# Two cross-attention layers on one core: later writes of split keys, maxima's rows loaded ahead of the key stacks, an earlier last output product

## The diff under test

- The step that writes a chunk of split keys to DRAM was `read k` in SyncE's part too; it is now a step `write k` of its own, put into the list three score tiles later, or before the next stack or key product.
- `stack u + 2` was put into the list on entering unit u. Now it comes behind `turn m u` and its rows' loads. Maxima of a unit are only planned once its stack is in the list, and the scores of a unit wait in the plan for `turn m` while other work goes on, where before all the unit's maxima were forced first.
- At the start, all chunks of the context are loaded ahead of Wq, both key products of sequence 0 run ahead of the fold of q, stack 0 is put right behind them, and the value products of sequence 0 are background work of unit 0 and no longer a loop ahead of the main one with 44 maxima.
- The turn of `att` comes in two parts (three blocks of 128 columns, then one). For the last sequence the first part is turned after unit 6 of 8, and the product with Wo becomes background work, of which 6 of 8 pieces need the first part only.
- Normalisation: bo is added to x by GpSimd earlier; VectorE subtracts the mean and multiplies by ln_g while ScalarE takes the root, then multiplies by 1/std and adds ln_b in one operation, where GpSimd did two. The plan counts these operations, and puts one in after every second score.

```diff
     def step(self, *name):
+        if name[0] == "stack":
+            self.write_keys(None)
         self.steps.append(name)
+
+    def write_keys(self, now):
+        while self.writes and (now is None or self.writes[0][0] <= now):
+            self.steps.append(self.writes.pop(0)[1])
...
                 self.step("read k", name[1], c)
+                self.writes.append((self.now + 3, ("write k", name[1], c)))
...
-                self.slow += [("variance", b), ("root", b), ("inverse", b)]
+                self.slow += [("variance", b), ("root", b)]
+                self.slow += [("centre", b, r) for r in range(self.QT)] + [("inverse", b)]
...
-        return unit < self.UNITS and unit <= self.at_unit + ahead and ("turn q", unit) in self.emitted and \
+        return unit < self.UNITS and unit <= min(self.stacked, self.at_unit + ahead) and ("turn q", unit) in self.emitted and \
...
         self.ring(*name)
+        if kind == "turn m" and self.next_stack == name[1] + 2:
+            self.load_stack()
...
+            z, at = divmod(name[1], self.UB)
+            final = z == 2 * self.B - 1
+            parts = {self.UB - 3: (0,) if final else (), self.UB - 1: (1,) if final else (0, 1)}.get(at, ())
+            for part in parts:
+                self.step("bias att", z, part)
+                self.turns += [(self.vector_free + 800, "turn att", z, q, part) for q in range(self.QT)]
...
         self.product("k", 0, 0)
+        self.product("k", 0, 1)
+        self.flush()
+        self.step("stack", 0)
         self.fold("q")
...
-        self.product("k", 0, 1)
-        self.flush()
-        self.step("stack", 0)
         self.product("q", 1)
...
-        ahead = [(("v", 0, g), p) for g in range(len(self.groups)) for p in range(self.pieces(("v", 0, g)))]
-        while sum(self.max_at) < self.CHUNKS + self.LEAD:
-            self.maximum(1)
-            self.maximum(0)
-            for _ in range(4):
-                if ahead and self.piece(*ahead.pop(0)):
-                    break
-            self.ready_turns(self.vector_free)
-        assert not ahead
-        self.flush()
         self.fold("o")
...
+        todo += [(3, 0, ("v", 0, g)) for g in v]
+        self.budget = 16000.0
...
+        todo.append((UNITS * NT, (UNITS - 3) * NT, ("o", 2 * B - 1)))
...
-            self.step("stack", u + 2)
+            self.next_stack = u + 2
+            if ("turn m", u) in self.emitted:
+                self.load_stack()
...
-        for half in (1, 0):
-            while self.max_at[half] < self.CHUNKS // 2 * (u + 1):
-                self.maximum(half)
-        self.need("turn m", u)
+    def load_stack(self):
+        self.step("stack", self.next_stack)
+        self.stacked, self.next_stack = self.next_stack, None
...
+        self.write_keys(s)
...
+            turned = s >= total or ("turn m", u) in self.emitted
+            entry = None if turned else next((x for x in self.turns if x[1:] == ("turn m", u)), None)
+            if entry and entry[0] <= max(self.free) + 200:
+                self.turn(entry)
+                continue
+            score = s < total and s - self.values_done < places and turned
...
-        self.product("o", z)
-        self.flush()
+        self.ensure("o", z)
...
                 elif kind == "o":
                     z, p = a
+                    swap, k = ([(0, k) for k in range(KT - 1)] + [(1, k) for k in range(KT)] + [(0, KT - 1)])[p]
                     if p == 0:
                         bank_free(e, ("o", z))
-                        e.wait_ge(s_taken["turn att"], QT * (z + 1))
+                        e.wait_ge(s_taken["turn att"], taken["turn att", z, QT - 1, 0])
                         weight_ready(e, "o", z >= B)
...
+                    if p == 2 * KT - 2:
+                        e.wait_ge(s_taken["turn att"], taken["turn att", z, QT - 1, 1])
...
+                elif kind == "centre":
+                    engine.scalar_tensor_tensor(out=y, in0=y, scalar=moments[:, q, 0:1], in1=row_bias[:, 2, :],
+                                                op0=ALU.subtract, op1=ALU.mult).then_inc(s_centre, 1)
...
-                    engine.tensor_scalar(y, y, moments[:, q, 0:1], rstd[:, q:q + 1], ALU.subtract, ALU.mult)\
-                        .then_inc(s_dve, 1)
...
+                    engine.scalar_tensor_tensor(out=y, in0=y, scalar=rstd[:, q:q + 1], in1=row_bias[:, 3, :],
+                                                op0=ALU.mult, op1=ALU.add).then_inc(s_out_row, 1)
...
             engine.dma_start(wk0[:, :, :], by_tile(w0["Wk"])).then_inc(s_w["wk0"], 16)
-            load_ctx(0, 0)
+            for c in range(NC):
+                load_ctx(0, c)
             load_lora("q")
             engine.dma_start(wq[:, :, :], by_tile(w0["Wq"])).then_inc(s_w["wq"], 16)
             load_xt(0)
-            for c in range(1, NC):
-                load_ctx(0, c)
...
-                elif kind == "read k":
+                elif kind == "write k":
```

More of the change, by code:

```diff
@@ L53, in __init__ @@
         self.ctx_now, self.ctx_since, self.chunk_product = [0] * NC, [0] * NC, [None] * NC
-        self.todo = []
+        self.todo, self.writes = [], []
+        self.stacked, self.next_stack = 1, None
         self.prologue()
@@ L146, in piece @@
             if self.tiles_of(name)[1]:
-                self.swap_count += 2
+                self.swap_count += 4 if name[0] == "o" else 2
                 self.swaps[name] = self.swap_count
@@ L281, in turn @@
             self.ring_free[bank] = self.vector_free + self.HOP
[L282 to L285, removed]
+        if kind == "turn o":
+            z, at = divmod(name[1], self.UB)
[4 more added lines that the diff above has]
+                self.turns += [(self.vector_free + 800, "turn att", z, q, part) for q in range(self.QT)]
     def ready_turns(self, at):
@@ L375, in ready @@
         if kind == "o":
-            return ("turn att", n, self.QT - 1) in self.emitted
+            return ("turn att", n, self.QT - 1, 0 if n == 2 * self.B - 1 else 1) in self.emitted
         if kind in "kv":
@@ L397, in choose @@
             return choice[2] if choice else None
-        return self.current[2]
+        name = self.current[2]
+        if name[0] == "o" and self.at == 2 * self.KT - 2 and ("turn att", name[1], self.QT - 1, 1) not in self.emitted:
+            return None
+        return name
     def work_wait(self):
@@ L502, in main @@
                 self.enter_unit(s // NT)
-            score = s < total and s - self.values_done < places
+            u = s // NT
+            turned = s >= total or ("turn m", u) in self.emitted
[4 more added lines that the diff above has]
+            score = s < total and s - self.values_done < places and turned
             score_wait = max(0.0, self.score_free[(2 * s + half) % 2] - self.begins("half", half)) if score else None
@@ L525, in main @@
                 s, half = s + half, 1 - half
-                self.norm()
+                if half:
+                    self.norm()
             elif row is not None and ring_wait == 0:
@@ L540, in main @@
                     waits.append((value_wait + (400 if n < want and score else 0), 2))
+                if entry:
+                    waits.append((max(0.0, entry[0] - max(self.free)), 3))
                 choice = min(waits)[1]
@@ L544, in main @@
                     s, half = s + half, 1 - half
-                    self.norm()
+                    if half:
+                        self.norm()
                 elif choice == 1:
                     self.maximum(row)
-                else:
-                    self.values(max(n, 1))
+                elif choice == 2:
+                    self.values(max(n, 1))
+                else:
+                    self.turn(entry)
+        self.write_keys(None)
         z = 2 * self.B - 1
@@ L557, in main @@
         assert not self.todo and self.current is None
+    NORM = {"sums": 950, "variance": 200, "root": 0, "centre": 620, "inverse": 200, "normalise": 620}
     def norm(self):
         if self.slow:
-            self.step(*self.slow.pop(0))
+            name = self.slow.pop(0)
+            self.vector_free = max(self.vector_free, max(self.free) - 1000) + self.NORM[name[0]]
+            self.step(*name)
 def cross_attention_pair(nc, x, xT, ctxT, mask, w0, w1, out):
@@ L743, in cross_attention_pair @@
         HALF = (slice(0, 64), slice(64, 128))
+        ATT_PARTS = (range(KT - 1), range(KT - 1, KT))
         def halves(p, tiles=1):
@@ L931, in tensor @@
                 elif kind == "turn att":
-                    z, q = a
-                    bank_free(e, ("turn att", z, q))
-                    e.wait_ge(s_taken["turn o"], UB * (z + 1))
+                    z, q, part = a
+                    bank_free(e, ("turn att", z, q, part))
+                    e.wait_ge(s_taken["turn o"], UB * (z + 1) - (0 if part else 2))
                     if z >= B:
-                        e.wait_ge(s_att_bias, z - B + 1)
```

(58 more changed lines are left out.)

20 lines of the change are left out of this document (8 added, 12 removed).

## What the kernel has to compute

```python
# L0: q_len 256, t_len 1601, H 512, 32 heads of 16, 8 key heads; batch of 4
q = lora_linear(x, Wq, Aq, Bq); k = lora_linear(ctx, Wk, Ak, Bk); v = lora_linear(ctx, Wv, Av, Bv)
attn = softmax(q @ k.T / sqrt(16)); x = x + lora_linear(attn @ v, Wo, Ao, Bo)
# L1: 32 key heads, mask over the 1601 keys
Q = x @ Wq.T + bq; K = ctx @ Wk.T + bk; V = ctx @ Wv.T + bv
attn = softmax(where(mask, Q @ K.T / 4, -inf)); y = x + (attn @ V) @ Wo.T + bo
out = (y - mean(y)) / sqrt(var(y) + 1e-5) * ln_g + ln_b
# lora_linear(x, W, A, B) = x @ W + 2 * (x @ A @ B); everything is float32
```

## Baseline

| | before |
|---|---|
| median of 3 runs | 1794.09 us (1790.18 to 1795.79) |
| profiled execution | 1793.7 us, its span 1791.9 us |
| TensorE busy | 1691.4 us (94%) |
| VectorE busy | 1257.1 us (70%) |
| ScalarE busy | 1022.8 us (57%) |
| GpSimd busy | 186.7 us (10%) |
| TensorE busy in 0 to 20, 20 to 40, 40 to 60 us | 7.15, 17.24, 7.07 us |
| TensorE busy in 200 to 1700 us | 1449.6 us |
| granted TensorE clock, mean | 0.968 |

### Profiler output for the unedited kernel

How to read it: one execution, slowest core, us unless ns; L and a number is a source line. 1 busy time by engine, 2 the same in 40 slices (tenths; PEclk the granted TensorE clock), 3 DMA queues, 4 the chain that set the end, 5 groups by cost and what they waited for, 6 DMA issues and landing times.

```text
span 1791.9 us, 43738 instructions
## 1 busy us (share of the span) xinstructions
PE 1691.4 (94%) x18340; PEld 1198.1 (67%) x18340; DVE 1257.1 (70%) x2743; ACT 1022.8 (57%) x1880; POOL 186.7 (10%) x268
## 2 busy tenths in 40 slices
PE   6699999899979999999999999999999999999996
PEld 3567666576646766565677777777777776777662
DVE  1667777666757878786776667778777777777761
ACT  0046666555645666565655555665666665666563
POOL 2010212001220001111211100001000001000101
PEclk9789999899989999999999999999999999999998
DMA  7831335303351223335335246334353444344210
GB/s 196 252 69 29 75 75 157 59 20 66 84 156 33 48 29 66 66 66 162 66 68 93 49 76 145 51 48 70 46 124 50 58 58 118 56 58 58 44 28 12
DMA packets 65029, 138.12 MB, mean 77 GB/s; under 512 B 12540, under 2 KB 49436, under 8 KB 64832
## 3 DMA queue, kind: packets, MB, share of 16 engines
q1 hardware_dynamic: 64832, 135.33, 37.1%
HBM read 97.84 MB, written 34.89 MB: 74 GB/s over the span
## 4 chain that ended last, share of the span: by engine, by line
PE 87%; DMA 4%; DVE 3%; ACT 2%; SPq 2%; issue 2%; POOL 1%; POOLq 0%; ACTq 0%
PE value L918 21%; PE ring L875 13%; PE work L806 12%; PE work L826 12%; PE score L900 8%; PE score L895 8%; PE work L851 3%; PE work L949 3%; PE ring L863 2%; PE work L834 2%; DMA k_stack<-k_dram 1%; DMA q_stack<-few_rows 1%; ACT p_sb L984 1%; SPq L1353 1%; PE ring L928 1%
## 5 line engine op out<-in xcount | busy, mean ns | idle before, releaser
L984 ACT ACTIVATE p_sb<-score 124x512 f32<-124x512 f32 (+1 forms) x1664 | 932.9, 598 | 645.4 <-PE score L895 334.7
L1084 DVE TENSOR_REDUCE chunk_max<-ring 128x1 f32<-128x402 f32 x2048 | 1056.0, 569 | 211.2 <-PE ring L875 198.7
L875 PE MATMUL ring<-k_stack,q_stack 64*128 64x402 f32 x2048 | 776.2, 453 | 27.6 <-issue 9.7
L918 PE MATMUL value<-p_sb,v_sb 124*32 124x256 f32 x6656 | 423.3, 388 | 0.4 <-ACT p_sb L984 0.4
L875 PEld LDWEIGHTS ring<-k_stack,q_stack 64*128 64x128 f32 x2048 | 358.2, 188 | 93.1 <-DVE chunk_max L1084 36.0
L895 PE MATMUL score<-q_stack,k_stack 64*124 64x512 f32 (+1 forms) x832 | 381.3, 511 | 19.6 <-DMA q_stack<-few_rows 17.2
L900 PE MATMUL score<-q_stack,k_stack 64*124 64x256 f32 (+1 forms) x1664 | 366.2, 320 | 8.5 <-DMA q_stack<-few_rows 6.2
L826 PE MATMUL work<-wv,ctx_sb 64*124 64x128 f32 x3840 | 367.1, 278 | 2.3 <-ACT v_sb L1006 1.0
L826 PEld LDWEIGHTS work<-wv,ctx_sb 64*124 64x124 f32 x3840 | 337.2, 186 | 12.0 <-PE work L826 4.6
L806 PE MATMUL work<-ctx_sb,wk 64*128 64x402 f32 x1280 | 308.9, 518 | 7.9 <-DMA ctx_sb<-ctxT 7.1
L918 PEld LDWEIGHTS value<-p_sb,v_sb 124*32 124x32 f32 x6656 | 189.4, 110 | 160.5 <-issue 52.4
(11 more groups left out here) (67 smaller groups left out, 573.6 us busy)
## 6 DMA issues: line engine op xcount, KB each, us to landing
k_stack<-k_dram SPq DMA_DIRECT2D x288, 200.1 KB
k_dram<-k_parts SPq DMA_DIRECT2D x60, 402.0 KB, 2.6
ctx_sb<-ctxT SPq DMA_DIRECT2D x24, 992.0 KB, 6.2
k_dram<-k_parts SPq DMA_DIRECT2D x20, 395.0 KB, 2.9
q_stack<-few_rows SPq DMA_DIRECT2D x256, 2.0 KB
wq<-l_Wq SPq DMA_DIRECT2D x2, 1024.0 KB, 11.6
xt_sb<-xT SPq DMA_DIRECT2D x4, 512.0 KB, 11.0
wo<-l_Wo SPq DMA_DIRECT2D x2, 1024.0 KB, 6.4
```

Source lines behind the costliest of these rows:

```text
L875: engine.matmul(ring[bank_of["max", u, half, m]][:, 0:MW], q_stack[rows, u % 3, j, q * P:(q + 1) * P], k_stack[rows, 2 * (z % 3) + (u % 2 ...
L918: done = engine.matmul(value_bank[32 * j:32 * j + 32, 0:S], v_sb[0:tn, seq % 2, i, head * VW:head * VW + 32], p_sb[0:tn, (2 * n + j % 2) % ...
L984: engine.activation(p_sb[0:tn, n % PLACES, :], score_bank[n % 2][0:tn, :], ACT.Exp, scale=SCALE).then_inc(s_exp, 1)
L1084: engine.tensor_reduce(chunk_max[:, u % 2, half, m // NM, m % NM:m % NM + 1], ring[bank_of["max", u, half, m]][:, 0:MW], AX.X, ALU.max)\
```

## Measured

Run time stayed within half a per cent, down by 0.34%.

The changed kernel takes 1787.82 us (median of 20 runs, 1780.16 to 1795.24), beside 1794.17 us for the kernel before in the same session. The ratio is 0.9966 with a 95% interval of 0.9954 to 0.9977: a gain of 6 us, where 36 us were forecast. The profiled execution took 1788.64 us, its span is 1786.9 us.

What follows compares the result with a forecast made beforehand. TensorE was taken to bound the kernel, with only its idle 100 us to win. Terms 9 + 3 + 16 + 3 + 1.5 + 4 + 1 = 37.5 us gave 1756.6 us, taken as 1758 us, range 1738 to 1779 us.

Steps and rivals of the forecast that it cites:

- the term for the earlier product with Wo: End of the kernel: a quarter of the last product stays behind the last score; the moved part fills waits, some 3 us won.
- That TensorE bounds the kernel and only its idle time can be won: Whole kernel: TensorE is busy 1691.4 of 1791.9 us, its arithmetic stays, so only its idle 100 us can be won.
- Start, 12 us: Before the first maximum: stack issued near 34 us, not 48.09, wins 9 us of idle time, plus 3 for the ramp.
- Middle, 16 us: Scores' waits of 17.2 + 6.2 us for rows in q_stack: rows ahead of stacks and later key writes remove some 16.
- Stacks as they are: Middle: key stacks are issued a little later, so their 7.2 us of waits were left unchanged.
- End, 9.5 us: After the last scores: 3 us from the product with Wo, 1.5 transposes, 4 normalisation, 1 shorter sum with bv.
- The strongest way to a slower kernel: Each of 62 later stacks makes the ring of maxima wait 1 us more, adding 62 us, for 1818 us; slower got 0.05.

## Looking back

### Why the prediction was wrong

The forecast was 1758 us, with 1738 to 1779 us as the range; measured were 1787.8 us, from 1794.2 us. The direction held, the size did not: 6 us came instead of 36.

The main cause: the change won 24.7 us by 40% of TensorE's work and gave most of it back in the last third. The new plan counts the time of the normalisation and puts a step of it behind every second score only. A unit is one of 64 groups of four heads, and its turn is the small transpose that passes its maxima on to its scores. In the new order the turns of units 52 and 63 stand 10.2 and 12.0 us behind the collecting of their maxima. The scores then wait 3.9 and 3.5 us for their rows, and TensorE's clock falls from 2.4 to 1.2 GHz for a while. With the normalisation placed and counted as before the changed kernel took 1768.9 us (0.9848 of the kernel before, against 0.9966); with only these late turns put in as soon as they were due, from unit 51 on, 1776.7 us (0.9894); with only that of unit 63, 1778.7 us (0.9919).

The step of the prediction that failed is the one on the middle. It took all 23.4 us of the scores' waits for their rows as loads that stand behind larger ones in SyncE's queue, and expected 16 us of them to go. They fell by 8.0 us only, to 15.4 us: what makes the rows late in the second layer is where the plan puts the turn, which the prediction did not look at. Next to it failed the term for the earlier product with Wo, 3 us won: with that product put back the changed kernel took 1780.8 instead of 1787.8 us.

Step by step:

- **That TensorE bounds the kernel and only its idle time can be won** held. But the prediction took its time per piece of work as given. It isn't: after the late turn of the last unit TensorE worked at the lower clock. In the trace of the changed kernel with only the loads of Wo moved, it was busy for the whole of 1740 to 1760 us at a granted 0.50. So taking away the last unit's wait of 3.5 us gave 8 us by the ratios (0.9966 and 0.9919), and 5.7 us by the two traces from 65% of the work on. The Trainium skill, in "TensorE: Matmul & The Clock Gate", What's actually happening, says that the default state is throttled and that activity releases the throttle. The fall after an idle stretch agrees with it; that 20 us without a gap stayed at half the clock does not fit activity as a release, and the measurement decides.
- **Start, 12 us.** The stack was issued at 39.97 us and not near 34 us, since SyncE waited for the splits of the keys. The 9.7 us of idle time went. What the step missed is that the same diff takes the first maxima out from ahead of the fold of o: the fold is now the next work of TensorE, and its factor was loaded behind the stack, for a new wait of 10.3 us. The start gave 5.7 us by 15% of the work. With these loads ahead of the stack the first maximum came at 55.3 us instead of 62.5 us, the lead was 16.0 us at 15% of the work, and the kernel took 1785.3 us (0.9932), as the end took 3.7 us of the lead back.
- **Middle, 16 us.** In the first layer the step held: the 17.2 us of waits for rows went to none. The lead grew by 19.0 us between 15% and 40% of the work, of which 13.0 us are idle time; the other 6.0 us are the clock, 0.99 instead of 0.97, which the prediction didn't count, so that the size fits is in part luck. The mechanism was half right. With the key writes back at their old place the waits came back by 2.8 us only, and the kernel took 1793.6 us (0.9995), so these writes are worth some 5 us; the greater part is left to the new order, in which a unit's turn stands ahead of the next key product, and its rows ahead of stacks and of loads of context. In the second layer the step failed: the 6.2 us that it took along grew to 15.4 us. The trace of the kernel before already spoke against it: at unit 32 the rows were issued at once behind the turn and landed in 1.94 us, with no large transfer ahead, and the turn itself stood 9.4 us behind the collecting. The prediction looked at what stood ahead of the small loads in SyncE's queue, and not at where the plan puts the turn that they wait for. A third wait, 2.7 us at unit 43, came with VectorE's sums and statistics of the normalisation between the last maxima and their turn.
- **Stacks as they are.** They were not: TensorE's waits for key stacks in the first layer grew from 7.2 to 10.5 us.
- **End, 9.5 us.** Behind the last score the terms held or were too small. The sum with bv took 0.44 us instead of 1.30 us, the transposes 0.32 us instead of 1.95 us, from the first sum with x to the end it was 8.5 us instead of 13.5 us. From the last `value` product to the end it was 15.8 us instead of 28.2 us, 12.4 us less. The quarter of the product with Wo that was left there took 4.3 us, at a granted clock of 0.50, where the kernel before did a half in 3.75 us at 1.00. But the last 5% of the work, with all this in it, took 115.0 us instead of 116.0 us. The product with Wo moved ahead pushed the last turn behind itself; with that product back behind the last score the kernel took 1780.8 us (0.9938), so the term that was counted as 3 us won was, as built, no gain and most likely a loss of some 5 us (the two intervals just overlap).
- **The strongest way to a slower kernel**, that maxima wait for their stack at every unit, did not come about: the waits of maxima for stacks grew by some 4 us in all.

What stays open: 3.8 us of the lead went between 40% and 65% of the work in many small pieces that I didn't follow, and 4.7 us near unit 43, where the chain shows VectorE with two sums of the product with Wo (1.28 us) and two sets of statistics (0.61 us each) between the last maxima and their turn; no run isolates that. Nor does a run tell whether it is the counting of the normalisation or its spreading that puts the turns late. And single traces of kernels with the same order differ by 5 us at 65% of the work, so that pieces of 2 or 3 us read from one trace are no more than likely.

### What to carry to other kernels

Where one planned order drives all engines, a change to what the plan counts is a change to everything behind it: look in the new order for the distance between a small result and the small work that passes it on, and compare it unit by unit with the old one. What a distance costs depends on what is left to do until the rows land: about 10 us cost 1.3 us of waiting at unit 32 and 3.9 us at unit 52. Let what heads a long chain (here a transpose of 0.28 us, whose rows reach the unit's scores 4 us later) be put in as soon as it is ready, not at the next border of something else. And when work is taken out from ahead of an instruction, check what that instruction itself waits for, and whether its loads stand early enough in the queue.

### What the runs showed of the hardware

After a wait of TensorE of 3.5 us the granted clock fell from 1.00 to 0.50, and it stayed there for very different times in kernels with the same order around it: 6.8 us in the changed kernel (1750.1 to 1756.9 us), 33.5 us with the loads of Wo moved (1739.5 to 1773.0 us, TensorE busy for 30.77 us of them), and from 1758.5 us to the end of the span with the key writes moved (TensorE busy for the whole of 1760 to 1780 us). The time from 95% of the work to the end was 115.0, 119.7 and 121.8 us in these three, and 111.4 us with the last turn in time. The kernel before shows the same behind its wait of 8.9 us at unit 16: the clock is 0.50 from 526.4 to 540.1 us, the last 6.3 us of it with TensorE busy. By the 20 timed runs of the changed kernel too, the longer ones mostly have the lower mean clock: 0.963 in the one of 1795.24 us, 0.974 in the one of 1780.16 us.

A root between exponentials costs ScalarE two table loads. The timeline of the changed kernel's ScalarE (start, us, line, operation):

```profile
1423.21 1.28 ACT L1074 ACT_TABLE_LOAD   x1
1424.51 0.20 ACT L1074 ACTIVATE rstd<-rstd 128x2 f32<-128x2 f32 x1
1424.73 1.28 ACT L1028 ACT_TABLE_LOAD   x1
1426.02 1.09 ACT L1028 ACTIVATE p_sb<-score 124x512 f32<-124x512 f32 x2
```

From the end of one exponential at 1423.19 us to the start of the next it is 2.8 us, and TensorE waited 2.4 us of it for a free score bank. The Trainium skill, in "ScalarE: Activation LUTs", What ACT_TABLE_LOAD costs, gives about 1283 ns for the load, which the trace agrees with at 1.28 us. It also gives a drain of about 1380 ns on top for each switch. The trace differs, and the measurement decides: the first load starts 0.02 us behind the exponential, the root 0.02 us behind its load, and the second load 0.02 us behind the root.
